# Adaptive-norm attention and experts: setup in two halves, paired score tiles, and PSUM banks assigned by the order maker

### What does this kernel compute?

```python
mod = (silu(c) @ wmod).reshape(8, 6, 1, 128)            # sa, ca, ga, sb, cb, gb
ga, gb = [(2 * (g >= 0) - 1) * maximum(abs(g), 0.25) for g in (ga, gb)]
h = layernorm(x) * (1 + ca) + sa                        # x: 512 x 128 per core
q, k = [gelu(rope(h @ w + b)) for w, b in ((wqr, bqr), (wkr, bkr))]
v = gelu(h @ wkv + bkv) @ wv + bv                       # 16 heads of 8 features
attn = softmax(causal(q @ k.T / sqrt(8))) @ v
x = x + ga * (attn @ wo + bo)
h = layernorm(x) * (1 + cb) + sb
# 16 experts, the top 8 by sigmoid(h @ gate_w.T) + expert_bias, weights normalised and times 2.826
y = sum_e comb[e] * ((silu(h @ wg[e].T) * (h @ wu[e].T)) @ wd[e].T) + shared expert
x = x + gb * y
```

### Which lines change?

- Setup by halves: x, the tables of the rotation, norm, projection, rotation, gelu, low parts, stacks and values work on 256 positions at a time, so that the attention of the first half can begin while the second half is set up. The root in the norm takes one third-order step and one second-order step in place of three second-order steps.
- Loads: two queues (SyncE and ScalarE) issue them; the modulation weights are split in those of the first norm and the others; identity and mask are made on POOL and not loaded. The three expert weights (1,088 KB each) stand at the end of the list of loads, without a wait.
- The clearing of the keys' array goes away for the first half (one DVE instruction writes all four lanes, with a factor that is one in the head's own lane and zero elsewhere); the second half is cleared by two instructions on DVE at the start.
- Row scores of two banks are reduced by one instruction; the column scores of two heads lie in two adjacent banks and one exponential reads both. Splitting the maxima and making the gates go from DVE to POOL.
- The list scheduler now includes the setup, and chooses PSUM banks as well: a tile takes banks that are free at its time, and PE waits for the reader that empties them. It puts in filler matmuls where PE would be idle for over 300 ns by its estimates.

```diff
-            sp.dma_start(xt[:, :, :], x.rearrange("(n p) e -> p n e", p=P)).then_inc(x_loaded, 16)
-            sp.dma_start(mod_sb[:, :], mod_in).then_inc(mod_loaded, 16)
+            rows = x.rearrange("(n p) e -> p n e", p=P)
+            sp.dma_start(xt[:, 0:HN, :], rows[:, 0:HN, :]).then_inc(x_loaded[0], 16)
             sp.dma_start(proj_sb[:, :], proj_in).then_inc(proj_loaded, 16)
-            sp.dma_start(trig_sb[:, :, :], trig).then_inc(trig_loaded, 16)
-            sp.dma_start(mask_sb[:, :].bitcast(U16), mask).then_inc(mask_loaded, 16)
-            sp.dma_start(wg_raw[:, :, :], wg).then_inc(wg_loaded, 16)
+            sp.dma_start(xt[:, HN:NT, :], rows[:, HN:NT, :]).then_inc(x_loaded[1], 16)
+            sp.dma_start(trig_sb[:, :, half(1)], trig[:, :, half(1)]).then_inc(trig_loaded[1], 16)
+            sp.dma_start(wmod_sb[:, :], wmod_in).then_inc(wmod_loaded, 16)
             sp.dma_start(wv_sb[:, :], wv).then_inc(wv_loaded, 16)
             sp.dma_start(late_sb[:, :], late_in).then_inc(late_loaded, 16)
+            sp.dma_start(wg_raw[:, :, :], wg).then_inc(wg_loaded, 16)
             sp.dma_start(wu_raw[:, :, :], wu).then_inc(wu_loaded, 16)
             sp.dma_start(wd_raw[:, :, :], wd).then_inc(wd_loaded, 16)
-            sp.wait_ge(pool_zero, 2 + QUADS)
-            sp.wait_ge(act_units, unit_no["keys", QUADS - 1] + 1)
+            sp.wait_ge(dve_zero, 2)
+            sp.wait_ge(dve_keys, 2 * QUADS)
             for c in range(LANES):
                 lane = slice(LANE * c, LANE * (c + 1))
-                sp.dma_start(k_stack[lane, :, c, HT:S].bitcast(F32), k_flat[lane, :, :]).then_inc(keys_laid, 16)
...
+            def rotated(h, t):
+                pool.wait_ge(dve_rot, proj_no[h, 2 * t + 1] + 1)
+                pool.tensor_tensor(rot[:, t, 0, half(h)], rot[:, t, 0, half(h)], rot[:, t, 1, half(h)], ALU.add).then_inc(rot_added[h], 1)
...
+            def split_maxima(h, g):
+                q = quad(h, g)
+                pool.wait_ge(dve_rows, rows_done[(h, g, 1, 0) if h == 0 else (h, g, 3, PAIRS - 1)])
+                if q >= 2:
+                    pool.wait_ge(pe_turns, q - 1)
+                dst = mcol[:, q % 2, :, :].rearrange("p n (c r) -> p n c r", c=LANES)
+                pool.tensor_copy(dst[:, :, :, MROW], mx[:, q % 2, :, :]).then_inc(pool_split, 1)
+                pool.wait_ge(pool_split, 2 * q + 1)
+                pool.tensor_tensor(dst[:, :, :, MROW + 1], mx[:, q % 2, :, :], dst[:, :, :, MROW].bitcast(F32), ALU.subtract).then_inc(pool_split, 1)
...
+            act.dma_start(first_sb[:, :], first_in).then_inc(first_loaded, 16)
+            act.dma_start(trig_sb[:, :, half(0)], trig[:, :, half(0)]).then_inc(trig_loaded[0], 16)
...
+            def probabilities(h, g, b, p):
+                if g >= 2:
                     act.wait_ge(pe_pv, pv_no[h, g - 2, HN * (h + 1) - 1] + 1)
-                u = unit_no["col", h, g, k]
-                act.wait_ge(pe_units, u + 1)
-                dst = prob_tile(h, g, k)
-                act.activation(dst, unit_tile(u)[:, 0:dst.shape[1]], ACT.Exp, scale=SCALE).then_inc(act_units, 1)
+                act.wait_ge(pe_cols, col_no[h, g, b, p] + 1)
+                width = 512 if (h, b) == (1, 0) else 384
+                act.activation(probs[h][:, g % 2, 2 * p:2 * p + 2, 512 * b:512 * b + width], two_banks("col", h, g, b, p)[:, :, 0:width],
+                               ACT.Exp, scale=SCALE).then_inc(act_cols, 1)
...
+            for g in range(0, QUADS, 2):
+                v.memset(k_stack[:, g:g + 2, :, HT:S].bitcast(F32), 0.0).then_inc(dve_zero, 1)
...
+            def keys(h, g):
+                dve.wait_ge(pe_keys, stack_no["keys"][h, g] + 1)
+                src = bank("keys", h, g)[:, 0:HT]
+                if h == 0:
+                    v.scalar_tensor_tensor(out=k_stack[:, g, :, 0:HT], in0=src.rearrange("p (a c) -> p a c", a=1).broadcast_to([P, LANES, HT]),
+                                           scalar=kbias, in1=klane.rearrange("p (c a) -> p c a", a=1).broadcast_to([P, LANES, HT]),
+                                           op0=ALU.add, op1=ALU.mult).then_inc(dve_keys, 1)
+                    return
+                for t in range(2):
+                    dve.wait_ge(act_gelu, 2 * gelu_no[1, t] + 2)
+                v.tensor_scalar(k_later[:, g // 2, g % 2, :].bitcast(F32R), src, kbias, None, ALU.add).then_inc(dve_keys, 1)
...
+            def row_max(h, g, t, p):
+                q = quad(h, g)
+                dve.wait_ge(pe_rows, row_no[h, g, t, p] + 1)
+                if q >= 2:
+                    dve.wait_ge(pool_split, 2 * (q - 1))
+                if t == 0:
+                    mx_of, src = mx[:, q % 2, 0, :], bank("row", h, g, t, p).rearrange("p (c k) -> p c k", c=LANES)
+                elif t == 1:
+                    mx_of, src = mx[:, q % 2, 1, :], two_banks("row", h, g, t, p).rearrange("p b (c k) -> p (b c) k", c=2)
                 else:
-                    tile_, dst = row_tile(n)[:, 0:384], mx[:, 2, t - LANES:t - LANES + 1]
-                v.tensor_reduce(dst, tile_.rearrange("p (a c) -> p a c", a=dst.shape[1]), AX.X, ALU.max).then_inc(dve_rows, 1)
-            def split_max(h, g):
-                q = quad(h, g)
-                ns = slice(HN * h, HN * (h + 1))
-                dve.wait_ge(dve_rows, row_no[h, g, ROW_TILES[h] - 1] + 1)
-                if q == 0:
-                    dve.wait_ge(pool_zero, 3)
-                else:
-                    dve.wait_ge(pe_units, unit_no[("turn", *divmod(q - 1, QUADS))] + 1)
-                dst = mcol[:, ns, :].rearrange("p n (c r) -> p n c r", c=LANES)
-                v.tensor_copy(dst[:, :, :, MROW], mx[:, ns, :]).then_inc(dve_mcol, 1)
-                dve.wait_ge(dve_mcol, 2 * q + 1)
-                v.tensor_tensor(dst[:, :, :, MROW + 1], mx[:, ns, :], dst[:, :, :, MROW].bitcast(F32), ALU.subtract).then_inc(dve_mcol, 1)
-                dve.wait_ge(dve_mcol, 2 * q + 2)
+                    mx_of, src = mx[:, q % 2, t - HN, 2 * p:2 * p + 2], two_banks("row", h, g, t, p)[:, :, 0:(t + 1) * P]
+                v.tensor_reduce(mx_of, src, AX.X, ALU.max).then_inc(dve_rows, 1)
...
+                width = (t + 1) * P
+                heads = (LANES, 2, 1, 1)[t]
+                mask = mask_sb[:, :].rearrange("p (a c) -> p a c", a=1).broadcast_to([P, heads, P])
+                for i, b in enumerate(bank_of["row", h, g, t, p]):
+                    c = 2 * p + heads * i
+                    dst = banks[:, b, 0:heads * width].rearrange("p (c k) -> p c k", c=heads)
+                    mm(dst, q_stack[:, g, t * P:width], k_stack[:, g, c:c + heads, 0:width], start=True, stop=False, skip_group_check=True)
+                for b in bank_of["row", h, g, t, p]:
+                    dst = banks[:, b, 0:heads * width].rearrange("p (c k) -> p c k", c=heads)
+                    last = mm(dst[:, :, t * P:width], identb[:, :], mask, start=False, stop=True, skip_group_check=True)
+                last.then_inc(pe_rows, 1)
...
+                dst = two_banks("col", h, g, b, p)
                 for j in range(2):
-                    block = j + 2 * (k // LANES)
+                    block = j + 2 * b
                     q0 = max(P * block - HT * h, 0)
-                    last = mm(unit_tile(u)[:, HT * j:HT * (j + 1) - q0], k_stack[:, g, k % LANES, block * P:(block + 1) * P],
-                              qm_stack[:, quad(h, g) % 2, q0:HT], start=(j == 0), stop=True, skip_group_check=True)
-                last.then_inc(pe_units, 1)
+                    for c in range(2):
+                        last = mm(dst[:, c, HT * j:HT * (j + 1) - q0], k_stack[:, g, 2 * p + c, block * P:(block + 1) * P],
+                                  qm_stack[:, quad(h, g) % 2, q0:HT], start=(j == 0), stop=True, skip_group_check=True)
+                last.then_inc(pe_cols, 1)
...
+HELD = dict(row=2, col=2, gate_up=3, down=2, queries=3, keys=3, proj=4)
...
+        at = add("dve", 1000 if h == 0 else 900, ("stats", h), at=(3600, 4300)[h])
+        at = add("dve", 1400, ("rstd", h), at)
+        at = add("dve", 580, ("normed", h), at)
+        xT = add("pe", 500, ("xT", h), at, takes=1)
+        hT = add(*(("dve", 420), ("act", 480))[h], ("hT", h), xT, empties=xT)
+        if h == 0:
+            first_hT = hT
+        proj = [add("pe", 440, ("proj", h, k), hT, takes=1, at=6500) for k in range(4)]
+        rot = [add("dve", 340, ("rot", h, k), proj[k], empties=proj[k], at=(7000, 8000)[h]) for k in range(4)]
+        low = []
+        for t in range(2):
+            eng, ns = (("dve", 420), ("pool", 700))[h]
+            at = add(eng, ns, ("add", h, t), rot[2 * t], rot[2 * t + 1])
+            at = add("act", 640, ("gelu", h, t), at)
+            gelus.append(at)
+            low.append(add("dve", 420, ("lo", h, t), at))
+        kv = add("pe", 480, ("kv", h), hT, takes=1, at=6500)
+        ckv = add("act", 330, ("ckv", h), kv, empties=kv)
+        gelus.append(ckv)
+        for g in range(QUADS):
```

(61 more changed lines are left out.)

979 lines of the change are left out of this document (503 added, 476 removed).

### What does the profiler show before the change?

One profiled execution on the slowest core, in us unless ns is written; L12 is line 12 of the kernel. 1 busy time (PEld: TensorE's weight loads), 2 busy tenths in 40 slices (PEclk: granted clock), 3 DMA queues, 4 the chain that ended last, 5 costly groups with the idle time before them and its releaser, 6 DMA issues.

```text
span 125.1 us, 2563 instructions; the slowest of 8 cores (123.2 to 125.1 us)
## 1 busy us (share of the span) xinstructions
PE 113.9 (91%) x856; PEld 84.6 (68%) x856; DVE 91.8 (73%) x242; ACT 81.1 (65%) x199; POOL 69.5 (56%) x109
## 2 busy tenths in 40 slices
PE   5969985899859999999999999999999999999970
PEld 2256323463646666677656688899998989999960
DVE  5778985499999866757897785437876897777751
ACT  4052039999957145677664878748659977888860
POOL 8619379997897624305050230804677785556660
PEclk9986999999997799999999999999999999999998
DMA  2999992000340000000000000000000001000001
GB/s 84 161 299 308 317 337 123 0 5 3 74 96 0 0 3 5 0 0 0 0 5 0 0 5 0 3 0 5 0 0 0 3 5 42 0 0 0 5 0 42
DMA packets 2872, 6.03 MB, mean 48 GB/s; under 512 B 395, under 2 KB 2092, under 8 KB 2476
## 3 DMA queue, kind: packets, MB, share of 16 engines
q1 hardware_dynamic: 2860, 5.88, 16.2%
HBM read 5.09 MB, written 0.26 MB: 43 GB/s over the span
## 4 chain that ended last, share of the span: by engine, by line
PE 59%; DVE 13%; POOL 8%; issue 7%; DMA 5%; ACT 4%; SPq 1%; POOLq 1%; DVEq 0%
PE banks L868 10%; PE banks L967 9%; PE banks L882 9%; PE banks L843 8%; DMA proj_sb<-in_proj 5%; PE banks L950 5%; PE banks L952 5%; PE banks L951 5%; DVE mx L638 3%; POOL k_stack L286 3%; DVE k_stack L618 3%; PE banks L845 2%; DVE mcol L651 1%; PE banks L853 1%; ACT q_stack L392 1%
## 5 line engine op out<-in xcount | busy, mean ns | idle before, releaser
L336 POOL TENSOR_TENSOR xt<-xt,qk 128x256 f32<-128x256 f32 x33 | 24.2, 733 | 15.0 <-ACT qk L483 13.1
L638 DVE TENSOR_REDUCE mx<-banks 128x1 f32<-128x512 f32 (+3 forms) x44 | 26.6, 638 | 6.9 <-PE banks L845 6.6
L444 ACT ACTIVATE probs<-banks 128x384 f32<-128x384 f32 (+1 forms) x48 | 23.9, 526 | 11.3 <-PE banks L868 10.7
L323 POOL TENSOR_SCALAR_AFFINE_SELECT probs<-probs 128x256 f32<-128x256 f32 x32 | 12.8, 408 | 29.1 <-ACT probs L444 29.0
L967 PE MATMUL banks<-wd_raw,hid 128*128 128x128 f32 x136 | 20.7, 278 | 0.6 <-DVE hid L731 0.5
L483 ACT ACTIVATE qk<-banks,comb 128x128 f32<-128x128 f32 x62 | 19.3, 368 | 3.0 <-PE banks L967 1.3
L722 DVE SCALAR_TENSOR_TENSOR qk<-qk,banks 128x256 f32<-128x256 f32 x34 | 14.2, 417 | 8.0 <-ACT qk L468 8.0
L868 PE MATMUL banks<-qm_stack,k_stack 128*128 128x256 f32 x96 | 19.2, 301 | 0.2
L843 PE MATMUL banks<-k_stack,q_stack 128*128 128x512 f32 (+1 forms) x44 | 19.3, 468 | 0.0
L967 PEld LDWEIGHTS banks<-wd_raw,hid 128*128 128x128 f32 x136 | 17.8, 190 | 1.2 <-DVE hid L731 0.9
L731 DVE TENSOR_TENSOR hid<-qk,banks 128x256 f32<-128x256 f32 x34 | 14.2, 419 | 3.7 <-PE banks L967 1.3
(11 more groups left out here) (126 smaller groups left out, 211.0 us busy)
## 6 DMA issues: line engine op xcount, KB each, us to landing
wg_raw<-in_wg SPq DMA_DIRECT2D x1, 1088.0 KB, 11.0
wu_raw<-in_wu SPq DMA_DIRECT2D x1, 1088.0 KB, 13.1
wd_raw<-in_wd SPq DMA_DIRECT2D x1, 1088.0 KB, 15.3
trig_sb<-in_trig SPq DMA_DIRECT2D x1, 512.0 KB, 8.4
k_stack<-trig_sb SPq DMA_DIRECT2D x4, 128.0 KB, 2.5
mod_sb<-in_mod SPq DMA_DIRECT2D x1, 384.5 KB, 5.3
proj_sb<-in_proj SPq DMA_DIRECT2D x1, 339.0 KB, 6.8
xt<-in_x SPq DMA_DIRECT2D x1, 256.0 KB, 3.1
```

The source lines that it names most:

```text
L336: pool.tensor_tensor(y, y, ye[:, n % 2, :], ALU.add).then_inc(pool_sum, 1)
L444: act.activation(dst, unit_tile(u)[:, 0:dst.shape[1]], ACT.Exp, scale=SCALE).then_inc(act_units, 1)
L638: v.tensor_reduce(dst, tile_.rearrange("p (a c) -> p a c", a=dst.shape[1]), AX.X, ALU.max).then_inc(dve_rows, 1)
```

### How long did it take before?

| what | value |
|---|---|
| time, median of 3 (lowest to highest) | 127.11 us (126.96 to 127.14) |
| span of the profiled execution, slowest core | 125.1 us (cores: 123.2 to 125.1) |
| PE busy, x instructions | 113.9 us (91%) x856 |
| DVE busy | 91.8 us (73%) x242 |
| ACT busy | 81.1 us (65%) x199 |
| POOL busy | 69.5 us (56%) x109 |
| mean granted PE clock, by core | 0.970 to 0.982 |

### What did the forecast say?

One setup chain was taken to bound the kernel up to the first row maximum, then PE work and what feeds it. 127.1 - 11.5 (earlier start) + 3.5 (given back) - 0.9 (shorter turns) = 118.2 us, range 114.8 to 122.8.

### Faster or slower?

New time over old: 1.0121, so slower.

The changed kernel takes 128.51 us (127.79 to 129.23) where the kernel before takes 127.12 us in the same job: a ratio of 1.0121, with a 95% interval of 1.0067 to 1.0175. It is 1.4 us slower; 8.9 us less had been forecast. All times here are medians; the ratios leave out the slower executions, in which as a rule the cores of one die ran at a lower clock.

A forecast was written before the change was run, and what follows sets the result against it.

The forecast's parts named there:

- the setup's chain sets the start of the attention: Setup up to the first row maximum at 26.50 us: one chain bounds it, and the change cuts that chain.
- it would come 11.5 us earlier, at 15 us: First row maximum: weights near 7 us, first projection near 8, about 6.5 us more for half-width steps and keys.
- 3.5 us of the lead would be given back among the scores: Attention: some 8 us of PE setup work moves among the scores; slack takes in part, 3.5 us is lost.
- shorter and paired instructions would speed the attention: Attention: paired exponentials and row maxima and removed DVE splits shorten PE's waits; shorter turns gain 0.9 us.
- The check by PE's busy time (119 us): Whole kernel: 113.9 us PE busy less 11.1 filler is 102.8; from 15 us, 4 done, plus 3.5 tail and 2.
- The rival that was named, too few banks beside the experts: Attention's second half: two-bank tiles and wrong durations make PE wait, 32 pairs at 0.4 us, 13 us, 128.5 us; slower 0.07.

### Why was the prediction wrong?

**The main cause.** Three events of core 3 tell it: the first row maximum; the third "turn" (the product that puts a quad's maxima beside its queries, one for each of eight quads); and the first hidden product of the experts (gate times up). The changed kernel is ahead of the old one by 5.9 us at the first row maximum (20.52 for 26.41 us) and behind it by 1.8 us at the third turn (38.84 for 37.05 us). The lead is lost on POOL and in DVE's waits for POOL. POOL makes the gates and the gated output weights, 6.5 us, in front of the rotation's additions of the second half, which start at 24.0 us with their inputs there at 21.6 us. Then two DVE subtractions (the low parts of q and k) take 1.95 and 1.89 us in place of 0.42, because a POOL multiplication of expert weights (1.8 us) runs beside each. PE waits 2.1 us for the first of them and 0.9 us for the second, and the granted clock falls to the lower level on seven of eight cores. The order is fixed, so what is late there is late when the experts start, and about 45 us of experts and tail stand behind that point.

That is shown and not only argued. Two kernels that take the last 13 experts in strict turn and differ only in POOL's order took 127.47 and 123.65 us: the first has POOL's order of the changed kernel; in the second the additions and the first splits of the maxima come before the gates, and the multiplications stand where DVE reads PSUM only. The second kernel has a ratio of 0.9723 to the kernel before, where the changed kernel has 1.0121. By steps: a first new order of POOL took 2.0 us off, the experts' order a further 1.0 us, and other places for the three multiplications a further 1.9 us (2.0, 0.7 and 2.3 us by the ratios). The last step, with the same instructions, removed two new meetings of DVE and POOL that the first step had made. With the multiplications alone moved the time fell by only 0.7 us, within the noise, though the subtractions went back to 0.42 us. How the 2.0 us divide between POOL's queue, the slow subtractions and the clock is not shown.

**The sum, term by term.** On core 3 the changed kernel gained 5.9 us up to the first row maximum where 11.5 had been forecast, gave back 7.7 where 3.5 had been, and gained 1.3 behind that where 0.9 had been: 0.5 us slower there, and 1.4 us on the slowest cores. Two terms were wrong, by 5.6 and 4.2 us; with either of them right the sum has the kernel faster.

**That the setup's chain sets the start of the attention, and that cutting it into halves brings the start forward: right.** The first maximum came 5.9 us earlier.

**That it would come 11.5 us earlier, at 15 us: a step that failed, mis-sized by half.** The weights were in time. But the first norm stands on DVE behind two clearings of the second half's keys and starts at 5.38 us, later than before (3.90 us). DVE, which takes its work in a fixed order, then had the second half's norm in front of the first half's turned input (hT) and rotation, and on five of eight cores the second half of x, which landed at 8.8 to 9.1 us, held that up: the first projection began at 10.6 us on core 3, not 8. From there to the first maximum 9.9 us passed, not 6.5: the first keys wait on DVE behind the values, which wait 1.3 us for POOL's clearing of 1.8 us. Putting hT in front of the second norm, and the gelus in front of the latent, did not mend it (124.16 us, against 123.65 us without that edit), as the clearing itself waits for the second norm. I had added up the steps of one half as a chain of its own and left out what the fixed orders put between them. What a fully mended setup would give was not tried.

**That 3.5 us of the lead would be given back among the scores: the step that failed and turned a gain into a loss.** The 3.5 us were taken as PE work moved there, without a row for how much the slack takes in. 7.7 us were given back by the third turn, and not as PE work: with the whole work in place and POOL's order changed, 4.0 us of it came back on core 3: that kernel is 6.1 us ahead at the first row maximum (20.34 us) and 2.2 us at the third turn (34.84 us), and so gives back 3.9 us, near the forecast. I had looked at the waits of PE and DVE in the kernel before and not at what POOL, which was given more to do in this stretch, would stand in front of, nor at whom its instructions would meet. The moved work is slower there too: the five gate instructions take 4.2 us on POOL, and four took 1.2 us on DVE before.

**That shorter and paired instructions would speed the attention: right, but not where it counts.** From the third turn to the eighth it took 28.9 us for 35.6 us before. The new order, however, puts the first half's output product and second norm behind the row maxima: the output product comes 7.4 us later than before (66.54 for 59.18 us), and the experts start 3.0 us later (78.10 for 75.12 us) though the eighth turn comes 5.0 us earlier. So the faster second half buys no earlier experts. No run put these steps earlier again, so what they cost by their place is not known.

**The check by PE's busy time (119 us): no check.** I took the filler's 11.1 us out of 113.9 us of PE busy time. But the changed kernel still has 8.4 us of filler, its stacks have 10.7 us of records for 7.0 and its projections 5.3 us for 3.6, and PE's busy time hardly moved (113.3 us). The Trainium skill says as much (Trainium Kernel Development and Optimization, Performance Expectations): matmul busy time is a bad metric for the distance to the limit, and MFU (the share of the peak rate that is used) and the busy share of weight loads are the good ones. Here weight loads are busy for 69% of the span, and for 70% in the kernel that took 123.65 us.

**The rival that was named, too few banks beside the experts: not what happened, though the direction was.** Its 128.5 us match the measured time by luck: 13 us on top of the sum of 118.2 are 131.2 us. Of PE's listed waits on core 3 one is for a bank, 1.0 us in the setup; beside the experts one weight load stood 1.3 us for the reader of a down product. 32 waits of 0.4 us are not there. What the new order did cost in the experts is smaller: every fourth expert it sets two downs in a row, and the last 14 experts take 1.28 us each where strict turn gives 1.16 us, 1.6 us in all.

**What of the difference is left.** The best run stands at 123.65 us, 5.4 us over the forecast; its first maximum is at 19.5 to 21.7 us by core, 4.5 to 6.7 us behind the 15 us of the forecast. The cores with the full clock from 8 to 20 us reach it at 19.5 us and end 2 us earlier (spans of 119.7 to 119.8 us) than the others (121.6 to 121.9 us). On those others the second half of x was late as well, so that their hT started 0.7 to 0.9 us later. That the setup accounts for most of what is left is argued from this, not shown.

### What carries over to other kernels?

In a kernel whose engines run fixed orders, price a moved piece of work by what it stands in front of and whom it runs beside, not by its own duration: here the places of five short POOL steps and three multiplications of weights, needed only much later, cost 3.8 us at the end, of a setup that had been shortened by 5.9 us. Before work is moved to POOL, list which DVE instructions will run at the same time and read SBUF, and put long POOL instructions beside DVE's reads of PSUM. Follow a lead through milestones up to the last stage's start; a stage that gets faster off that path buys nothing.

### What did the runs show of the hardware?

- A DVE instruction with two SBUF inputs and a POOL tensor_tensor did not run side by side: beside a POOL instruction of 1.8 us, a subtraction of 256 columns took 1.89 to 1.96 us for 0.42, and one on two elements 1.77 us for 0.16. In these the DVE instruction's own size didn't matter; it ended about when POOL's did. Not slowed were row maxima that read PSUM (0.68 and 1.2 us), a reciprocal with one SBUF input (0.35 us, beside a multiplication of 1.56 us), and the same subtraction beside POOL's clearing of 1.8 us, which reads nothing (0.43 us). One SBUF input is not always safe: a tensor_scalar on two elements took 0.41 us for 0.17 beside a POOL affine_select of 0.41 us. The Trainium skill has this rule (SBUF — State Buffer, SBUF: two separate sides): the two share one pair of ports as an exclusive lock, held for a whole instruction, which a DVE instruction needs in a 2-port mode, or with two SBUF inputs when POOL's reads SBUF. For two SBUF inputs these traces agree with it, with the numbers above.
- The low clock followed a gap: in the changed kernel PE had nothing for 2.1 us at about 25.4 us, and the granted clock then fell to 1.2 GHz for a part of 26 to 38 us on seven of eight cores (means of 0.54 to 0.81 in 26 to 32 us). The eighth core had the same gap of 2.1 us and kept 2.4 GHz, so the gap alone does not decide it. With the gap gone it stayed at 2.4 GHz there on all cores.
- In the setup of the run that took 123.65 us, the five cores that met the lower clock between 8 and 20 us reached the first maximum 1.8 to 2.2 us later than the three that did not, and ended about 2 us later; 0.7 to 0.9 us of it they had already when hT started.
